# A graph layer on one core: sort one-hots a step ahead, and five smaller changes of order and place

## The edit

The one-hots of a batch stand a step ahead of the matmuls that use them (`hots` and `steps`, which were one list), and the parts of TensorE that wait for VectorE's counts stand a step behind them. Chunk 3 has 42 columns, not 46, and chunks 4 and 8 two more each. From chunk 2 on the scan reads its constant one from PSUM, where it is written before each chunk's first scan. One product of the sum is done in two halves. The last x part of the node layer (`n == 6`) is worked out beside group 96 as the six others were, and no longer after the last group. GpSimd scales the first 13 blocks of the output, in place of VectorE, and its waits for a free ring buffer come once for two groups, for the later of both. ScalarE loads its root table ahead of the squares of the second output span.

```diff
-LOAD = [50, 30, 40, 46, 52, 52, 52, 52, 51]
+LOAD = [50, 30, 40, 42, 54, 52, 52, 52, 53]
...
-def sorts(k, *steps):
-    for i, s in enumerate(steps):
-        at(VECTOR, s, (SORT, k, i))
-        at(TENSOR, s, (SORT, k, i))
+def sorts(k, hots, steps):
+    for i, (v, t) in enumerate(zip(hots, steps)):
+        at(VECTOR, v, (SORT, k, i))
+        at(TENSOR, t, (SORT, k, i))
+        HOT_STEP.append(v)
...
     for k in range(4, CHUNKS):
-        a = 15 + 12 * (k - 4)
-        at(VECTOR, a - 2, (MATCH, k, 0))
-        at(VECTOR, a - 1, (SCAN, k, 0))
-        at(VECTOR, a, (SCAN, k, 1), (TOTAL, k, 0))
-        at(TENSOR, a, (OFFSET, k, 0))
-        at(VECTOR, a + 2, (OFFSET, k, 0))
-        at(TENSOR, a + 2, (DEST, k, 0))
...
-        steps = [21, 21, 22, 23, 23, 24, 25, 25, 26] if k == 4 else list(range(a + 6, a + 6 + len(batches(k))))
-        sorts(k, *steps)
...
+        r = SURE[k - 1] // GT - 4
+        at(VECTOR, r - 17, (MATCH, k, 0))
+        at(VECTOR, r - 16, (SCAN, k, 0))
+        at(VECTOR, r - 15, (SCAN, k, 1), (TOTAL, k, 0))
+        at(TENSOR, r - 14, (OFFSET, k, 0))
+        at(VECTOR, r - 13, (OFFSET, k, 0))
+        at(VECTOR, r - 12, (SUM, k, 0))
+        at(TENSOR, r - 12, (DEST, k, 0))
...
+        sorts(k, range(r - 10, r - 1), range(r - 9, r))
+        at(TENSOR, r - 1, (CLOSE, k, 0))
+        at(VECTOR, r, (READ, k, 0))
-    for n in range(6):
+    for n in range(7):
         at(TENSOR, 84 + 2 * n, (NODE_X, n, 0))
...
                 elif name == SCAN:
+                    one = ones[0:EP, 0:1]
+                    if k >= 2:
+                        one = one_ps[k % 2]
+                        if i == 0:
+                            dve.wait_ge(w_parted, k - 1)
+                            then(D.tensor_copy(one, ones[0:EP, 0:1]))
...
-                        count[:, a:b], ones[0:EP, 0:1].to_broadcast([EP, b - a]), in_win[:, a:b], 0.0, ALU.mult, ALU.add))
+                        count[:, a:b], one.to_broadcast([EP, b - a]), in_win[:, a:b], 0.0, ALU.mult, ALU.add))
...
-                    then(D.tensor_tensor(p3[i], p3[i], win3[:, :, a:b], ALU.mult))
+                    mark(D.tensor_tensor(p3[i][:, 0:HALF], p3[i][:, 0:HALF], win3[:, 0:HALF, a:b], ALU.mult))
+                    then(D.tensor_tensor(p3[i][:, HALF:WIN], p3[i][:, HALF:WIN], win3[:, HALF:WIN, a:b], ALU.mult))
...
-                if g >= RING:
-                    pool.wait_ge(*first_done(g - RING))
+                if g >= RING and g % 2 == 0:
+                    pool.wait_ge(*first_done(g + 1 - RING))
...
+            b0, b1 = LAST_SPLIT[0]
+            pool.wait_ge(ln_inverse, 1)
+            P.tensor_tensor(yc[:, b0:b1, :], yc[:, b0:b1, :],
+                            stat[:, 0, b0:b1].unsqueeze(2).to_broadcast([LO, b1 - b0, NF]), ALU.mult).then_inc(ln_first, 1)
...
             node_out(1)
-            x_part(6, False)
             hidden(6)
...
             hidden(5)
-            squares(1)
             hidden(6)
             act.wait_ge(fills_ready, FILLS)
+            A.activation(root[:], eps_sb[:], ACT.Sqrt)
+            squares(1)
             deviation(0)
```

More of the change, by code:

```diff
@@ L73, in batches @@
     return [(a, min(BATCH, LOAD[k] - a)) for a in range(0, LOAD[k], BATCH)]
-MATCH, SCAN, TOTAL, OFFSET, SUM, SLOTS, DEST, WINDOW, SORT, READ, CARRY, CLOSE, ENCODE, NODE_X, RESIDUAL = (
+MATCH, SCAN, TOTAL, OFFSET, SUM, SLOTS, DEST, WINDOW, SORT, READ, CARRY, CLOSE, ENCODE, NODES_OF, NODE_X, RESIDUAL = (
     "match", "scan", "total", "offset", "sum", "slots", "dest", "window", "sort", "read", "carry", "close", "encode",
-    "node_x", "residual")
+    "nodes_of", "node_x", "residual")
 VECTOR, TENSOR = {}, {}
@@ L85, in at @@
     table.setdefault(step, []).extend(parts)
-def sorts(k, *steps):
-    for i, s in enumerate(steps):
-        at(VECTOR, s, (SORT, k, i))
-        at(TENSOR, s, (SORT, k, i))
-    assert len(steps) == len(batches(k))
+def sorts(k, hots, steps):
[3 more added lines that the diff above has]
+        HOT_STEP.append(v)
+    assert len(hots) == len(steps) == len(batches(k))
+HOT_STEP = [-1] * len(batches(0))
 def plan():
@@ L97, in plan @@
     at(TENSOR, 0, (CARRY, 1, 0))
-    sorts(1, 0, 0, 0, 1, 1)
+    sorts(1, [0, 0, 0, 1, 1], [0, 0, 0, 1, 1])
     at(TENSOR, 1, (CLOSE, 1, 0))
[L100 to L118, removed]
@@ L119, in plan @@
-    at(TENSOR, 13, (CLOSE, 3, 0))
-    at(VECTOR, 15, (READ, 3, 0))
-    for k in range(4, CHUNKS):
-        a = 15 + 12 * (k - 4)
-        at(VECTOR, a - 2, (MATCH, k, 0))
-        at(VECTOR, a - 1, (SCAN, k, 0))
-        at(VECTOR, a, (SCAN, k, 1), (TOTAL, k, 0))
-        at(TENSOR, a, (OFFSET, k, 0))
-        at(VECTOR, a + 2, (OFFSET, k, 0))
-        at(TENSOR, a + 2, (DEST, k, 0))
[L129 to L134, removed]
-        steps = [21, 21, 22, 23, 23, 24, 25, 25, 26] if k == 4 else list(range(a + 6, a + 6 + len(batches(k))))
-        sorts(k, *steps)
-        last = steps[-1]
-        at(TENSOR, last, (CLOSE, k, 0))
-        at(VECTOR, last + 2, (READ, k, 0))
@@ L140, in plan @@
-    for n in range(6):
+    at(VECTOR, 1, (NODES_OF, 2, 0))
+    at(VECTOR, 2, (READ, 1, 0), (MATCH, 2, 0), (SCAN, 2, 0))
+    at(VECTOR, 3, (SCAN, 2, 1), (TOTAL, 2, 0))
+    at(TENSOR, 3, (OFFSET, 2, 0))
+    at(VECTOR, 4, (OFFSET, 2, 0), (SUM, 2, 0), (ENCODE, 2, 0))
+    at(TENSOR, 4, (DEST, 2, 0))
+    at(VECTOR, 5, (SUM, 2, 1), (DEST, 2, 0), (SLOTS, 2, 0))
+    at(TENSOR, 5, (WINDOW, 2, 0))
+    at(TENSOR, 6, (CARRY, 2, 0))
+    at(VECTOR, 6, (WINDOW, 2, 0))
+    sorts(2, [5, 6, 6, 7, 7, 8, 8], [6, 6, 7, 7, 8, 8, 8])
@@ new lines, in plan @@
+    at(TENSOR, 8, (CLOSE, 2, 0))
+    at(VECTOR, 7, (NODES_OF, 3, 0), (MATCH, 3, 0))
+    at(VECTOR, 8, (SCAN, 3, 0))
+    at(VECTOR, 9, (READ, 2, 0), (SCAN, 3, 1), (TOTAL, 3, 0))
+    at(TENSOR, 9, (OFFSET, 3, 0))
+    at(VECTOR, 10, (OFFSET, 3, 0), (SUM, 3, 0), (ENCODE, 3, 0))
+    at(TENSOR, 10, (DEST, 3, 0))
+    at(VECTOR, 11, (DEST, 3, 0), (SUM, 3, 1))
+    at(TENSOR, 11, (WINDOW, 3, 0))
+    at(VECTOR, 12, (WINDOW, 3, 0), (SLOTS, 3, 0))
+    at(TENSOR, 12, (CARRY, 3, 0))
+    sorts(3, [12, 13, 13, 14, 15, 16, 17], [13, 14, 14, 15, 16, 17, 17])
@@ new lines, in plan @@
+    at(TENSOR, 17, (CLOSE, 3, 0))
+    at(VECTOR, 11, (NODES_OF, 4, 0))
+    at(VECTOR, 16, (ENCODE, 4, 0))
+    at(VECTOR, 18, (READ, 3, 0))
+    for k in range(4, CHUNKS):
+        r = SURE[k - 1] // GT - 4
[6 more added lines that the diff above has]
+        at(TENSOR, r - 12, (DEST, k, 0))
+        at(VECTOR, r - 11, (DEST, k, 0), (SUM, k, 1))
+        at(VECTOR, r - 10, (SLOTS, k, 0))
+        at(TENSOR, r - 10, (WINDOW, k, 0))
+        at(VECTOR, r - 9, (WINDOW, k, 0))
+        at(TENSOR, r - 7, (CARRY, k, 0))
+        sorts(k, range(r - 10, r - 1), range(r - 9, r))
+        at(TENSOR, r - 1, (CLOSE, k, 0))
+        at(VECTOR, r, (READ, k, 0))
@@ L149 @@
 CODED = {0: (0, COL0[1]), 1: (COL0[1], COL0[2]), 2: (COL0[2], COL0[3]), 3: (COL0[3], COL0[4]), 4: (COL0[4], ECOL)}
-CODED_STEP = {3: 2, 8: 3, 10: 4}
+CODED_STEP = {5: 2, 11: 3, 17: 4}
 CARRY_AT = {s + 1: k for s, parts in TENSOR.items() for name, k, i in parts if name == CARRY}
 SORT_STEP = [-1] * len(batches(0)) + [s for s in sorted(TENSOR) for name, k, i in TENSOR[s] if name == SORT]
-SIGNALLED = [n for n, s in enumerate(SORT_STEP) if s < 0 or s in [t - d for t in SORT_STEP[n + SORTS:n + SORTS + 1] for d in (0, 1)]]
+SIGNALLED = [n for n, s in enumerate(SORT_STEP) if s < 0 or n + SORTS < len(HOT_STEP) and HOT_STEP[n + SORTS] < s + 2]
 BAT0 = [sum(len(batches(j)) for j in range(k)) for k in range(CHUNKS)]
@@ L306, in build @@
         eps_sb = sb("eps_sb", [LO, 1])
+        root = sb("root", [LO, 1])
         sort_ps = [ps(f"sort_ps{i}", [128, V, 128]) for i in range(2)]
@@ L317, in build @@
         window_ps = [t[0:1, 128:256] for t in flat_ps]
+        one_ps = [t[0:EP, 511:512] for t in flat_ps]
         pre_ps = [ps(f"pre_ps{i}", [128, 512]) for i in range(2)]
@@ L321, in build @@
         y_banks = [e_ps[1], turn_ps, pre_ps[0], e_ps[0], turn_ps, pre_ps[0]]
-        hid_banks = [flat_ps[0], flat_ps[1]] * 3 + [pre_ps[1]]
+        hid_banks = [flat_ps[0], flat_ps[1]] * 3 + [flat_ps[0]]
         work_ps = [pre_ps[0], pre_ps[1], e_ps[0], e_ps[1]]
@@ L330, in build @@
                  "hot_ready w_placed hotT_ps_ready hotT_ready hot32_ready step_ready pre_ready h1_ready e_ready e2_ready seg_ready "
-                 "agg_added agg_whole hx_ps_ready hx_ready x_centred hid_ps_ready hid_summed hid_ready y_ready y_read ln_var ln_squares ln_sd ln_done out_stored").split()
+                 "agg_added agg_whole hx_ps_ready hx_ready x_centred hid_ps_ready hid_summed hid_ready y_ready y_read ln_var ln_squares ln_sd ln_done ln_inverse ln_first out_stored").split()
         (src_in, src_rest_in, dst_in, w_landed, x_in, w1_in, b2_in_sem, w2_in, nodes_in, iotas_ready, fills_ready, zeros_ready,
@@ L337, in build @@
```

(42 more changed lines are left out.)

## The computation

```python
def _L0_gnn_ref(h, row, col, dist, eW1, eb1, eW2, eb2, nW1, nb1, nW2, nb2):
    edge_in = jnp.concatenate([h[row], h[col], dist], axis=1)
    e = jax.nn.silu(edge_in @ eW1 + eb1)
    e = jax.nn.silu(e @ eW2 + eb2)
    agg = jax.ops.segment_sum(e, row, num_segments=h.shape[0])
    node_in = jnp.concatenate([h, agg], axis=1)
    return jax.nn.silu(node_in @ nW1 + nb1) @ nW2 + nb2

out = _layernorm(x + _L0_gnn_ref(x, src, dst, edge_weight1, ...), axis=-1)
```

## The kernel as it stood

| | |
|---|---|
| median of three runs (lowest, highest) | 812.05 us (808.65, 813.2) |
| the profiled execution, and its span | 813.13 us, 811.3 us |
| TensorE matmul, busy | 643.7 us, 79% of the span |
| VectorE busy | 480.3 us, 59% |
| GpSimd busy | 451.2 us, 56% |
| ScalarE busy | 305.4 us, 38% |
| mean granted TensorE clock | 0.87 of full speed |

### Profiler output for the unedited kernel

One profiled execution on the slowest core, in us unless ns is written; L12 is line 12 of the kernel. 1 busy time (PEld: TensorE's weight loads), 2 busy tenths in 40 slices (PEclk: granted clock), 3 DMA queues, 4 the chain that ended last, 5 costly groups with the idle time before them and its releaser, 6 DMA issues.

```text
span 811.3 us, 15560 instructions
## 1 busy us (share of the span) xinstructions
PE 643.7 (79%) x4815; PEld 505.9 (62%) x4815; DVE 480.3 (59%) x1582; ACT 305.4 (38%) x707; POOL 451.2 (56%) x459
## 2 busy tenths in 40 slices
PE   6875688698879879786878698869887879777696
PEld 3453466487657657664766476657666767666585
DVE  6984889984588455864676477765642323122245
ACT  6422232433433333432343333333433434242455
POOL 1065555565767666736663667656766666564500
PEclk9986678897989798987998789978997979797998
DMA  4111111111111111111110111111111111151201
GB/s 122 51 36 43 40 30 37 40 37 44 43 37 44 42 44 40 43 28 45 44 44 27 44 40 46 41 44 40 43 44 43 43 44 46 43 42 37 41 2 41
DMA packets 17077, 34.15 MB, mean 42 GB/s; under 512 B 8118, under 2 KB 9335, under 8 KB 17000
## 3 DMA queue, kind: packets, MB, share of 16 engines
q0 software_dynamic: 14080, 28.86, 13.6%
q1 hardware_dynamic: 2478, 3.36, 1.5%
q10 hardware_dynamic: 442, 0.93, 0.4%
HBM read 30.67 MB, written 2.40 MB: 41 GB/s over the span
## 4 chain that ended last, share of the span: by engine, by line
PE 42%; DVE 25%; another core or an unknown queue 16%; issue 11%; ACT 3%; DVEq 2%; DMA 1%; ACTq 0%
PE e_ps L660 12%; PE pre_ps L660 10%; PE seg_ps L660 9%; PE sort_ps L660 7%; DVE load_hot L1116 5%; DVE agg L1177 3%; PE turn_ps L765 2%; DVE row_hot L1112 2%; DVE col_hot L1111 2%; DVE count L978 2%; DVE hot L1162 1%; DVEq L1169 1%; DVE place L1017 1%; ACT h L535 1%
## 5 line engine op out<-in xcount | busy, mean ns | idle before, releaser
L652 POOL DMA_INDIRECT q_rows<-q_table,q_index x440 | 447.6, 1017 | 315.4 <-issue 107.9
L1177 DVE TENSOR_TENSOR agg<-agg,seg_ps 128x125 f32 x416 | 93.7, 282 | 252.0 <-remote 166.0
L529 ACT ACTIVATE hotT<-turn_ps 128x512 bf16<-128x512 bf16 x110 | 65.6, 596 | 370.2 <-remote 212.0
L660 PE MATMUL pre_ps<-hotT,p_table 128*128 128x128 bf16 x1320 | 157.9, 237 | 20.1 <-issue 19.8
L660 PE MATMUL seg_ps<-hot,e 128*128 128x125 f32 x880 | 139.0, 303 | 17.6 <-DVE agg L1177 9.3
L660 PE MATMUL e_ps<-w_sb,h 128*128 128x128 f32 x880 | 144.0, 308 | 11.3 <-issue 10.9
L660 PEld LDWEIGHTS pre_ps<-hotT,p_table 128*128 x1320 | 127.3, 109 | 40.7 <-issue 26.8
L660 PEld LDWEIGHTS e_ps<-w_sb,h 128*128 128x128 f32 x880 | 120.1, 209 | 40.4 <-issue 40.2
L660 PE MATMUL pre_ps<-ident_f,q_rows 128*128 128x128 f32 x440 | 135.3, 307 | 7.8 <-issue 7.7
L660 PEld LDWEIGHTS seg_ps<-hot,e 128*128 128x128 f32 x880 | 120.9, 211 | 23.3 <-issue 20.1
L660 PE MATMUL sort_ps<-load_hot,row_hot 125*128 125x400 bf16 (+4 forms) x425 | 90.4, 358 | 44.1 <-DVE load_hot L1116 35.8
(11 more groups left out here) (184 smaller groups left out, 469.3 us busy)
## 6 DMA issues: line engine op xcount, KB each, us to landing
q_rows<-q_table,q_index POOLq DMA_INDIRECT x440
q_table<-q_in_sb SPq DMA_DIRECT2D x1, 784.0 KB
x_sb<-in_x_dram ACTq DMA_DIRECT2D x1, 700.0 KB
q_table<-q_in_sb SPq DMA_DIRECT2D x1, 616.0 KB
out_dram<-x_sb SPq DMA_DIRECT2D x1, 364.0 KB
out_dram<-x_sb SPq DMA_DIRECT2D x1, 224.0 KB
w_in<-in_edge_weight_dram SPq DMA_DIRECT2D x1, 185.9 KB
dst_i<-in_dst_dram SPq DMA_DIRECT2D x1, 185.9 KB
```

Of the source, the lines that this page charges most:

```text
L529: A.activation(hotT[:, g % TURNED, :], hotT_ps, ACT.Copy).then_inc(hotT_ready, 1)
L652: P.indirect_dma_start(q_rows[:, g % RING, j, :], None, q_table, bass.IndirectOffsetOnAxis(ap=q_index[:, GT * g + j:GT * g + j + 1], axis= ...
L660: return nc.tensor.matmul(o, lhsT, rhs, start=start, stop=stop, **kw)
L1177: D.tensor_tensor(o, o, seg_ps[:, j * LO:(j + 1) * LO], ALU.add).then_inc(agg_added, 1)
```

## Timing with the edit

Change in run time: +7.7%.

The kernel after takes 876.6 us (median of ten runs), the kernel before 812.8 us beside it: a ratio of 1.0765, 95% interval 1.0720 to 1.0811, so between 7 and 8% slower (the ratio leaves out executions in a slower state, the medians do not). The profiled execution of after has a span of 868.6 us against 811.3 us, 57.3 us more, and a mean granted TensorE clock of 0.836 against 0.870.

A forecast was written before the change was run, and what follows sets the result against it. TensorE was taken to bound the main loop's steps; 812 - 28 (one-hots) - 2 (totals) + 7 (additions) + 0 = 789 us, with a little doubt 791, between 771 and 812 us 8 times in 10.

The forecast's parts named there:

- GpSimd's waits in pairs: Main loop: one buffer wait per two groups is off the path, as GpSimd needs 4 x 1.01 of 6.7 us; counted 0.
- The one-hots' wait, 35.8 us: Main loop: TensorE's 28 waits for a sort batch's last one-hots; made a step earlier, 25 to 30 us won.
- the wait for VectorE's additions: Sorting steps: VectorE falls behind, so TensorE's wait for its additions, 9.3 us, grows by 5 to 8 us.
- The strongest way to the other side: Nearly every sorting step: later additions stop TensorE 0.7 us more than one-hots did, later gathers add; about 820 us.
- the constant in PSUM and the split product: VectorE's scan constant and a sum's product in two halves: both off the path, no term in the sum.
- The tail: After the main loop: 1.02 us of scaling leaves VectorE, ScalarE's squares follow its table load; at most 1 us either way.

## Afterwards

### Why the prediction was wrong

**The main cause.** GpSimd's wait for a free buffer, once for two groups, makes it issue eight gathers in a row. In this kernel TensorE's issue dries up some 8 us into such a run and recovers 1.3 us after its end, and it then works for a while at the lower clock. With the single waits put back alone in the new kernel it took 802.62 us, 1.0003 times the old one's time; the pairs put alone into the old kernel made it 1.0699 times as long; eight gathers with a fill of 0.97 us in their middle took 820.7 us, 1.0111 times the old one's time; and runs of sixteen took 997.9 (one execution). In the two traces TensorE idles 53 us more late in the gathers' runs (from 7.5 us after their start) and some 52 us less early in them. Over the whole span, which is 57.3 us longer, TensorE idles 24.0 us more, and the same 4,815 matmuls take 33.3 us more, as more of them run at the lower clock (mean granted clock 0.836 against 0.870).

**The step that failed.** The prediction said that GpSimd's waits in pairs are off the path, because GpSimd needs 4 x 1.01 us of the 6.7 us of a group, and put them into its sum at nothing. In the old kernel the pairs alone cost 7.0%. GpSimd did stay far from full: 447.2 us busy of 868.6. But the prediction took an engine's slack for proof that its order is free, and asked only whether it has time for its gathers. The rows were not what TensorE lacked: of the 52.3 us by which its issue time grew (gaps in which it waits for nothing that the profile shows), 0.6 us is at the first layer, which reads them. What the pairs changed is when GpSimd is quiet, and in pauses of its gathers TensorE's issue and its signals catch up. So GpSimd was on the path already: in the old kernel, between 125 and 680 us, 65 of 72 runs of gathers started within 0.4 us after a signal with which TensorE ends a step, and a signal whose matmuls ended during a run came some 3.1 us after them (median), where one outside a run took 0.015 us. The old trace also had a warning: after a wait for the sorted indices GpSimd caught up with twelve gathers from 446.7 to 461.9 us, and from 454 us on TensorE's matmuls came one or two at a time, with gaps of up to 1.14 us and no operand missing (start us, us, instruction, idle before):

```profile
459.04 0.26 PE L660 MATMUL pre_ps<-hotT,p_table 128*128 128x128 bf16 x1 [0.43 <-issue]
460.44 0.27 PE L660 MATMUL pre_ps<-hotT,p_table 128*128 128x128 bf16 x1 [1.14 <-issue]
```

The trace was read for what TensorE waited for by name, and those gaps, under "issue", were left as a given: 73.6 us in all, twice the one-hots' wait that the prediction counted on.

**The one-hots' wait, 35.8 us: right that it goes, wrong that the time follows.** It fell to 2.1 us, in the new kernel and in the new one with single waits. Of this 25 to 30 us were forecast as won. With single waits the rest of the change brought nothing that can be measured (ratio 1.0003, interval 0.9969 to 1.0037). In that kernel's profile the wait for VectorE's additions is 15.7 us where it was 9.3, growth of 6.4 us, as the forecast 5 to 8; and the issue gaps are 99.7 us where they were 73.6, 26.1 us more, which the forecast did not have. All waits of TensorE together fell by 11.4 us only, from 158.2 to 146.8, and some 10 us of that are no gain of the change, as the old kernel itself was faster by as much when this one was measured. That faster steps run TensorE into the gathers' runs more often fits (its idle time late in runs is 42 us against 30), but no run isolates it. When each group's wait was also put one group later, the new kernel took 774.8 us, 0.968 of the old one's time. How much of that comes from the one-hots and how much from the later wait is open: the old kernel was not tried with the later wait.

**The strongest way to the other side** was named as VectorE's later additions in nearly every sorting step, with the late gathers adding to it, at 820 us. The direction came, but by luck, as the mechanism did not: in the new kernel the wait for the additions is 7.1 us, less than before, and gathers asked for a group later, but singly, made the kernel faster.

**The small parts.** That the constant in PSUM and the split product hardly count was right by their own times: a scan takes 1.566 us against 1.560, and the halves of a product 0.49 and 0.47 us against 0.83 for the whole. The tail was right: from the end of the last segment sum to the end of the span it took 14.8 us before and 14.4 us after, for a forecast of no more than 1 us either way. Within it, 1.02 us of scaling left VectorE, and a wait of 1.22 us for GpSimd came to it.

### What to carry to other kernels

An engine with slack still has a rhythm that others live on: before its waits are merged, look at what the others do during its longest unbroken runs in the trace at hand. Gaps that the profile puts down to "issue" are a term of the sum like any other; where they lie in time, and what else is going on there, can be read from the kernel before. The same holds for signals: look at how long after an engine's instruction those that wait for it start. And a wait that is taken away is time won only if nothing else was hidden behind it.

### What the runs showed of the hardware

TensorE can stand still with all operands there, while GpSimd issues gathers without a pause, and its signals then come late: 3.5 us after the matmul in the median, 0.015 us outside the runs. The gaps have a grain: in the new kernel between 125 and 680 us, successive records of TensorE (matmuls and weight loads) start 0.70 to 0.75 us apart 84 times, and 0.75 to 0.80 us apart never; in the old one it is 47 times and 3 times. Half the bytes changed nothing (82 against 83 us idle late in runs). What on the chip links the gathers and TensorE is not shown by any run here. The Trainium skill says in "Runtime: NRT & Kernel Launch", section "Instruction fetch mechanics", that a sequencer streams its instructions through a DMA queue of its own and that this is hidden behind the pace at which it dispatches them. The runs do not point to the fetch: of the 34 late parts of runs in the new kernel, the 11 with a 16 KB packet of the profile's instruction queue q8 in them are idle for 0.50 of their time (mean), and the 23 without one for 0.55. The profile does not say which engine such a packet is for.

The work moved to GpSimd held VectorE up. In the tail of the kernel after (start us, us, instruction):

```profile
861.98 1.58 POOL L669 TENSOR_TENSOR x_sb<-x_sb,stat 125x832 f32<-125x832 f32 x1 [34.04 <-DVE stat L1245]
...
862.20 1.64 DVE L1238 TENSOR_TENSOR squared<-x_sb 125x256 f32<-125x256 f32 x1
```

VectorE's square of 125 x 256, 0.42 us elsewhere in this tail, starts 0.22 us after GpSimd's scaling, takes 1.64 us and ends 0.28 us after it. The Trainium skill says in "SBUF — State Buffer", section "SBUF: two separate sides", that VectorE and GpSimd share a pair of ports, that a VectorE instruction with two inputs in SBUF contends for it with a GpSimd instruction that reads SBUF, and that whichever starts first holds it for its whole instruction while the other waits. The trace agrees: the square multiplies `x_sb` by itself, and takes 1.64 against 0.42 us. So moving 1.02 us of scaling off VectorE cost it 1.22 us of waiting here.
